# Expert stage of a graph layer: ScalarE copies the second bias row of each tile, and VectorE adds it, scaled by the gate, before the second product ends

### Which function is being tuned?

```python
mu = jnp.mean(x, axis=-1, keepdims=True)
var = jnp.mean(jnp.square(x - mu), axis=-1, keepdims=True)
xn = (x - mu) * jax.lax.rsqrt(var + EPS) * gamma + beta
logits = jnp.einsum('bsd,de->bse', xn, Wr) + br
top_vals, top_idx = jax.lax.top_k(logits, K)          # K = 2 of E = 8
w = jax.nn.softmax(top_vals, axis=-1)
w_full = jnp.einsum('bsk,bske->bse', w, jax.nn.one_hot(top_idx, E, dtype=w.dtype))
for e in range(E):                                    # D = 256, H = 512, DOUT = 256
    h = jax.nn.gelu(jnp.einsum('bsd,dh->bsh', xn, W1[e]) + b1[e], approximate=False)
    y_e = jnp.einsum('bsh,hd->bsd', h, W2[e]) + b2[e]
    y = y + y_e * w_full[..., e, None]
```

### Which lines change?

ScalarE copies the bias row of the tile's expert into a buffer `b2t` ahead of the tile's last gelu, and waits for that on the result of two tiles earlier (`y_done`) to be finished. In the first part VectorE adds this buffer to the product and no longer reads the expert's number for it. In the second part VectorE adds gate times bias to the mixed row before the product ends, and one scalar_tensor_tensor then takes the product out of PSUM with the gate; the W1 columns of the tile two ahead are copied first in the step, then the mixing with the first choice, then the copy of the destinations.

```diff
-        biased = moe(D)
+        b2t = [moe(D) for _ in range(2)]
...
                 for c in range(H // P):
                     if c % 2 == 0:
                         act.wait_ge(S["h_psum"], i * 2 + (c // 2 + 1))
+                    if c == H // P - 1:
+                        at_least(act, S["y_done"], i + 1)
+                        nc.scalar.activation(b2t[b], b2B[:, bass.ds(e, 1), :].rearrange("p a h -> p (a h)"), ACT.Identity)
                     last = nc.scalar.activation(hT[b][:, c, :], bank[2 + 2 * b + c // 2][:, (c % 2) * P:(c % 2 + 1) * P], ACT.Gelu,
                                                 bias=b1c[:, bass.ds(e, 1), c])
                 last.then_inc(S["hT_done"], 1)
...
             def results(i, b, uses):
-                e = expert_of(i)
                 dve.wait_ge(S["y_psum"], i + 2)
-                TT(yb[b], bank[6 + b][:, 0:D], b2B[:, bass.ds(e, 1), :].rearrange("p a h -> p (a h)"),
-                   ALU.add).then_inc(S["y_done"], 1)
+                TT(yb[b], bank[6 + b][:, 0:D], b2t[b], ALU.add).then_inc(S["y_done"], 1)
...
-            def blended(i, b, k, j):
-
-                e = expert_of(i)
+            def with_bias(i, b, j):
+
+                dve.wait_ge(S["hT_done"], i + 2)
+                STT(blend[b], b2t[b], wsecond[b][:, :], blend[b], ALU.mult, ALU.add).then_inc(S["t_done"], 1)
+
+            def blended(i, b, j):
+
+                dve.wait_ge(S["t_done"], j * 2 + (b + 1))
                 dve.wait_ge(S["y_psum"], i + 2)
-                TT(biased, bank[6 + b][:, 0:D], b2B[:, bass.ds(e, 1), :].rearrange("p a h -> p (a h)"),
-                   ALU.add).then_inc(S["t_done"], 1)
-                dve.wait_ge(S["t_done"], j * 2 + (b + 1))
-                STT(yb[b], biased, wsecond[b][:, :], blend[b], ALU.mult, ALU.add).then_inc(S["y_done"], 1)
+                STT(yb[b], bank[6 + b][:, 0:D], wsecond[b][:, :], blend[b], ALU.mult, ALU.add).then_inc(S["y_done"], 1)
...
             with loop(dve, 0, rest) as j:
                 k = half + j
                 for b in range(2):
-                    dve.wait_ge(S[f"first{b}"], j * 16 + 16)
+                    expert_columns(k * 2 + (b + 2), b)
+                    premixed(k * 2 + b, b, j)
                     numbers_back(k * 2 + b, b, k)
-                    ahead(k * 2 + b, b, k)
-                    premixed(k * 2 + b, b, j)
-                    after(k * 2 + b, b, k)
-                    blended(k * 2 + b, b, k, j)
+                    destinations(k * 2 + (b + 2), b, k + 1)
+                    row_again(k * 2 + (b + 2), b, k + 1)
+                    with_bias(k * 2 + b, b, j)
+                    blended(k * 2 + b, b, j)
```

More of the change, by code:

```diff
@@ L960, in _ @@
             act.wait_ge(S["b1_loaded"], 16)
+            act.wait_ge(S["bias_loaded"], 16)
             act.sem_inc(S["hT_done"], 1)
@@ L1526, in _ @@
                 premixed(m * 2 + b, b, rest)
-                blended(m * 2 + b, b, m, rest)
+                with_bias(m * 2 + b, b, rest)
+                blended(m * 2 + b, b, rest)
         @block.tensor
```

### What does the profiler show before the change?

One profiled execution on the slowest core, in us unless ns is written; L12 is line 12 of the kernel. 1 busy time (PEld: TensorE's weight loads), 2 busy tenths in 40 slices (PEclk: granted clock), 3 DMA queues, 4 the chain that ended last, 5 costly groups with the idle time before them and its releaser, 6 DMA issues.

```text
span 1097.6 us, 26629 instructions
## 1 busy us (share of the span) xinstructions
PE 957.1 (87%) x6320; PEld 820.4 (75%) x6321; DVE 726.9 (66%) x2600; ACT 624.1 (57%) x1771; POOL 624.3 (57%) x1088
## 2 busy tenths in 40 slices
PE   3957977989999999999898549999999799999996
PEld 2635657888888888888775339899899777777775
DVE  4844475878888888888768834444444466666664
ACT  4538644667776777767448735555555344444442
POOL 2892376666666776766427725766522354544444
PEclk9988998999999999999999869999999899999998
DMA  8322213631000100023125544434322123222321
GB/s 234 79 25 81 64 21 92 199 97 28 16 16 16 27 19 16 16 19 26 17 63 194 195 112 129 135 119 120 103 74 63 56 89 91 88 87 79 96 85 53
DMA packets 64618, 86.19 MB, mean 79 GB/s; under 512 B 17895, under 2 KB 52676, under 8 KB 64318
## 3 DMA queue, kind: packets, MB, share of 16 engines
q1 hardware_dynamic: 44661, 43.16, 14.7%
q0 software_dynamic: 18944, 40.84, 13.3%
q10 hardware_dynamic: 966, 1.74, 0.5%
HBM read 54.18 MB, written 33.01 MB: 79 GB/s over the span
## 4 chain that ended last, share of the span: by engine, by line
PE 20%; issue 10%; DVE 9%; DVEq 7%; POOL 3%; DMA 2%; SPq 0%; POOLq 0%; ACT 0%; ACTq 0%
PE banks L1842 8%; PE banks L1852 8%; DVEq L1439 5%; POOL send_d L652 3%; DVE R L1476 2%; DVE R L1484 2%; PE banks L1794 1%; PE banks L1833 1%; DMA R<-send_d 1%; DVE dest_now L1450 1%; DMA out_dram<-R,dest_now 1%; DVE R L1343 1%; DVE R L1462 0%; DVE R L1487 0%; DVE get_now L1444 0%
## 5 line engine op out<-in xcount | busy, mean ns | idle before, releaser
L1842 PE MATMUL banks<-R 128*128 128x128 f32 x1696 | 213.7, 280 | 12.6 <-issue 7.8
L1842 PEld LDWEIGHTS banks<-R 128*128 128x128 f32 x1696 | 201.6, 195 | 18.1 <-issue 12.9
L1852 PE MATMUL banks<-R 128*128 x848 | 201.5, 381 | 0.0
L939 ACT ACTIVATE R<-banks,bet_c,gam_c 128x128 f32<-128x128 f32 x212 | 85.4, 453 | 159.1 <-PE banks L1833 156.9
L949 ACT ACTIVATE R<-banks,b1c 128x128 f32<-128x128 f32 x424 | 132.1, 364 | 70.6 <-PE banks L1842 70.3
L1852 PEld LDWEIGHTS banks<-R 128*128 128x128 f32 x848 | 154.3, 192 | 16.5
L1462 DVE COPY R<-R 128x1024 f32 x106 | 74.1, 699 | 82.0 <-PE banks L1842 41.8
L652 POOL DMA_INDIRECT send_d<-R,slot_all x98 | 96.5, 985 | 49.0 <-issue 40.8
L1666 PE MATMUL banks<-R 128*128 128x126 f32 (+5 forms) x768 | 106.7, 283 | 10.1 <-ACT R L841 10.1
L1666 PEld LDWEIGHTS banks<-R 128*128 128x128 f32 x768 | 98.0, 195 | 22.9 <-ACT R L841 21.2
L665 POOL DMA_INDIRECT first_d<-R,dest_now x54 | 59.0, 1093 | 96.6 <-DVE R L1468 86.9
(11 more groups left out here) (321 smaller groups left out, 1850.4 us busy)
## 6 DMA issues: line engine op xcount, KB each, us to landing
R<-send_d SPq DMA_DIRECT2D x106, 131.0 KB, 2.2
R<-in_L_ffn_W_dram SPq DMA_DIRECT2D x16, 512.0 KB, 4.7
R<-in_x_dram SPq DMA_DIRECT2D x14, 512.0 KB, 3.9
R<-in_x_dram SPq DMA_DIRECT2D x5, 1024.0 KB, 21.7
rec_d<-R SPq DMA_DIRECT2D x1, 3125.0 KB
send_d<-zrow SPq DMA_DIRECT2D x14, 131.0 KB, 7.7
send_d<-R,slot_all POOLq DMA_INDIRECT x98
R<-incl_d,R POOLq DMA_INDIRECT x80
```

The costliest lines, as they stand in the source:

```text
L939: last = nc.scalar.activation(xmT[b][:, kb * P:(kb + 1) * P], bank[b][:, kb * P:(kb + 1) * P], ACT.Identity, bias=bet_c[:, kb:kb + 1], sca ...
L1842: last = mm(bank[2 + 2 * b + c // 2][:, (c % 2) * P:(c % 2 + 1) * P], w1c[b][:, kb, c * P:(c + 1) * P], xmT[b][:, kb * P:(kb + 1) * P], st ...
L1852: last = mm(bank[6 + b][:, 0:D], hT[b][:, c, :], w2s[:, bass.ds(e, 1), c, :].rearrange("p a h -> p (a h)"), start=(c == 0), stop=(c == H / ...
```

### How fast was the old version?

| | |
|---|---|
| time, median of 3 | 1101.61 us (1101.25 to 1101.87) |
| profiled execution, its own time | 1099.49 us |
| span in the profile | 1097.6 us |
| busy, share of the span | PE 87%, PEld 75%, DVE 66%, ACT 57%, POOL 57% |
| 862 to 1097 us | the second part of the expert stage |
| 950 to 1000 us, busy | PE 46.26, DVE 32.15, ACT 23.16, POOL 24.93 us, PEclk 1.00 |
| 740 to 850 us, busy | PE 108.61, DVE 51.62, ACT 59.45, POOL 50.66 us, PEclk 1.00 |
| ACT L939, x212 | 85.4 us busy, 159.1 us idle before it |

### Faster or slower?

The kernel now needs 3.3% less time.

The changed kernel takes 1068.09 us (median) against 1101.74 us of the kernel before beside it, a ratio of 0.967 (95% interval 0.9632 to 0.9708). It is faster by about 33 us; the forecast was 1078 us, with 1069 as the lower end, so the measured time lies 0.9 us under the range. One of the four executions of the changed kernel was a slow one of 3340.71 us, which the median counts and the ratio leaves out.

A forecast was written before the change was run, and what follows sets the result against it. The prediction took VectorE to bound the expert stage's second part: 0.46 us less a tile, 23.5 us over 51 tiles, with order and pause counted as nothing. It forecast 1078 us, between 1069 and 1092; faster 0.87, same 0.06, slower 0.07.

The forecast's parts named there:

- VectorE set the pace: Expert stage, second part: VectorE bounds each tile at 4.39 us, two tiles taking 961.89 to 970.66.
- TensorE's 3.73 us was the next bound: TensorE alone needs 3.73 us a tile, seen in the first part, so it doesn't stop the second part's gain.
- the read costs 0.52 us: Second part: VectorE idles 0.52 us under "issue" before each of 51 bias additions, reading the expert's number; the change removes it.
- its end 0.46 us a tile net: Second part: gain from removing the read, after 0.06 us more for the scalar_tensor_tensor; 23.5 us over 51 tiles.
- the forecast's tile of 3.92 us: Second part: predicted time of a tile after the change, 0.46 us less than before.
- changes the order, not the sum: Second part: moving the W1 copy to the front of VectorE's step was counted as no gain in the tile's time.
- the pause between the two parts: Between the expert stage's parts: the earlier copy lets one more first product run there, counted as nothing.
- GpSimd might hold the tile at 3.9 us: Second part: two transfers of about 1.1 us plus gaps make about 3.9 us; gaps above 1 us would give about 1097 us.
- ScalarE be late in both parts: Bias copy's wait and place before the last gelu cost 0.1 us for about 104 tiles: 1112 us; slower overall given 0.07.
- 0.84 us for the least gap between GpSimd's transfers: Second part: smallest gap seen between GpSimd's transfers, used in its estimate of about 3.9 us a tile.

### Why the forecast had the sign and missed the size

**The main cause, shown.** In the second part of the expert stage VectorE's own chain of instructions set the pace, 4.40 us a tile, and idle time in it came from reading the expert's number into a register, twice a tile. The change takes one of these reads away and puts the other behind a longer instruction, which covers part of it. VectorE's chain falls to 3.54 us, under the 3.73 us that TensorE needs: with two more instructions on VectorE, 0.79 us together, a tile took 4.33 us. Its starts in the two traces, averaged from 890 to 1040 us, add up to the same: 4.39 us before, less 0.67 us where the bias read was, less 0.23 us for the new order, and 0.05 us more for the scalar_tensor_tensor in place of the addition, make 3.54 us. So VectorE has time to spare now, and the second part runs at TensorE's pace: 3.71 us a tile on the average, 34.9 us less over the part. With 2.5 us won in the first part and between the parts, and 5.5 us lost ahead of the expert stage, that is the 32 us between the two profiles; the 5.5 us are no part of the change, since a second profile of the same kernel reaches that stage 6.3 us sooner.

**That VectorE set the pace and TensorE's 3.73 us was the next bound: right.** The first products start 3.73 us apart now, TensorE is busy 50.00 of 50 us where it was 46.26, and in every second tile VectorE waits 0.42 us for the second product.

**That the read costs 0.52 us, and its end 0.46 us a tile net: right mechanism, and a term that was sized too small.** With the old order and ScalarE's copy the tile took 3.81 us, and with a fixed bias row in place of the read 3.83 us, 0.59 and 0.57 us under 4.40. This is 0.11 of the 0.21 us by which the forecast's tile of 3.92 us missed 3.71. The 0.52 us of the idle row counts only from the end of the instruction before. That instruction, a copy of 0.16 us, is pipelined into the next when nothing lies between: 0.07 us from start to start with the change in the old order, against 0.71 to 0.76 us with the read between:

```profile
949.43 0.16 DVE L1461 COPY gates<-R 128x2 f32<-128x2 f32 x1
949.50 0.48 DVE L1485 SCALAR_TENSOR_TENSOR R<-R,wsecond 128x256 f32<-128x256 f32 x1
```

**That moving the copy of the W1 columns to the front "changes the order, not the sum": wrong, and this is the step that failed.** The forecast put the order at nothing; it is 0.23 us of VectorE's chain in the changed kernel. With the new order alone, the reads and instructions as before, a tile took 3.89 us, 0.51 us less than 4.40, and with the W1 copy alone moved to the front 3.95 us, 0.44 us less. On top of the read that is gone the order is worth the other 0.10 of the 0.21 us (3.81 to 3.71), most of it in the first and the last tiles of the part. I added up instructions and idle times as if an idle time belonged to the instruction behind it. It belongs to the sequencer, which starts the read about 0.1 us after the start of the instruction ahead, and what is ahead is what the order decides: 0.78 us of idle time behind a copy of 0.15 us, 0.44 us behind an instruction of 0.48 us. The Trainium skill, Perfetto Trace Analysis, section DVE / Act Engine Instruction, says that the sequencer goes on to the next instruction once it has pushed one into the wait queue; the trace agrees so far that the read runs beside the instruction ahead: with the copy in front, its table load runs from 960.49 to 960.79 us and that instruction from 960.38 to 960.86 us. What the forecast had in its hands for this was the row of the W1 copy with 0.78 us of idle time under "issue".

This covering is only half of what the order alone gave. In every second tile the loop's jump back now lies between the long instruction and the read, and VectorE still stands idle 0.75 us ahead of the copy. From the last instruction of a tile to the mixing the copy's place won 0.18 us there and 0.29 us in the other tiles, 0.23 us of the 0.44. The other 0.21 us came from the second read, ahead of the bias addition, whose table load took 0.30 us where it had taken about 0.5 us.

**Why the miss is small all the same.** The two halves don't add up. Taken singly they are worth 0.58 and 0.51 us, together 0.68 us, because TensorE stops the gain and because about half of the order's gain was a shorter second read, which is gone when that read is taken away. The forecast's 3.92 us a tile became 3.71, 51 x 0.21 = 10.7 us: that is about the distance from 1078 to 1068 us, and it put the time 0.9 us under the range. That the two agree so well is partly luck: the pause between the two parts, which the forecast counted as nothing, got 1.66 us shorter, the first part 0.83 us, and the expert stage happened to begin 5.49 us later in the profiled execution.

**That GpSimd might hold the tile at 3.9 us, or ScalarE be late in both parts: neither came.** The forecast took 0.84 us for the least gap between GpSimd's transfers. They follow at gaps down to 0.30 us in the changed kernel, and did so at times in the kernel before, as here in the two timelines, first of the changed kernel:

```profile
955.59 1.07 POOL L665 DMA_INDIRECT out_dram<-R,dest_now  x1 [0.30 <-issue]
```

```profile
1073.79 1.02 POOL L665 DMA_INDIRECT out_dram<-R,dest_now  x1 [0.30 <-issue]
```

So the 0.84 us was not the least in that trace, and it was a wait for VectorE, as its row says ("<-DVE R"). ScalarE's copy takes 0.41 us, and the first part went from 211.22 to 210.39 us.

**What stays open.** Why the table load of the second read, the one for the bias row, took longer in the kernel before isn't settled. Between 880 and 1040 us 36 of its 37 loads took 0.41 to 0.57 us, and all those of the first read, the one for the W1 columns, 0.30 to 0.33 us; with the copy in front or with the new order all of VectorE's loads there took 0.30 to 0.32 us. A rival that no run tests is that loads of one table by several engines delay each other. TensorE, ScalarE and SyncE read the same table, and each of the 36 long loads began at most 0.32 us after a load by TensorE and within 0.63 us of one by ScalarE, while no other engine's load began within 0.7 us of a first read; the one short load of the second read had TensorE's as near, but none of ScalarE's within 0.7 us. In the kernel with the copy in front TensorE's and ScalarE's loads took up to 0.54 us instead.

### What carries over to other kernels?

An idle time under "issue" ahead of an instruction that uses a register is the engine's sequencer at work on that register. It runs beside the instruction ahead, so put a long one there (and look whether a loop's jump comes between the two), or take the read to an engine with time to spare; when both are done, one of them may be spare, since the next engine's floor comes first. Before a gap is taken as an engine's least, ask whether it follows a release at a constant distance: then it is a wait, and goes when the release comes earlier. And where a part ahead of the change varies by several microseconds, compare stages, not totals.

### What did the runs show of the hardware?

- Ahead of the W1 copy, a read of a number into a register on VectorE costs 0.92 to 0.94 us from the start of the instruction ahead to the start of the copy: a table load of 0.30 us, register operations of 0.19 us, and small pieces between. With the loop's jump back between the two it was 1.23 us (956.22 to 957.45 with the copy in front). The same load took 0.41 to 0.57 us in one place of the kernel before.
- A scalar_tensor_tensor of 128 x 256 took 484 ns on the average with an operand in PSUM and 473 to 485 ns with all in SBUF; moving it to PSUM cost nothing that shows.
- GpSimd issued an indirect transfer 0.30 us after the end of the one before it when its release lay far enough back (in the changed kernel the transfer before ended at 955.29, this one started at 955.59, VectorE's result had ended at 954.62), and 0.9 us after the release when it had to wait for it (VectorE's result ended at 962.37 in the kernel before, the transfer started at 963.28).
